# The third feed-forward of a gated cross-attention stack rewritten: router logits computed in the attention before it, 32-wide gather and scatter, 16-key scores

## The chip, the cores and the metric

One core of one Trainium2 chip. The metric is device time in microseconds, before: 1591.86, the median of three runs (1590.14 to 1592.84). PE is the tensor engine (PEld its weight loads), DVE the vector engine, ACT the scalar engine, POOL GpSimd, SP the engine that issues the transfers.

## The reference

Four layers over x of 32 sequences of 128 tokens by 128 features; each adds a gated cross-attention and then a gated feed-forward. The change touches the third layer. Its attention (16 heads of 64, softmax over 128 context tokens and a null key) is computed as before. Its feed-forward is a small transformer block over 15 chosen tokens of each sequence:

```python
weights = (x @ router_w)[..., 0] + router_b[0]          # x: layer-normed input
topv, topi = jax.lax.top_k(weights, k)                  # k = 16
sel_mask = weights > topv[:, -1]                        # 15 tokens
x_sel, pos_sel, w_sel, m_sel = ... gathered at sort(topi[:, :15])
hn = rmsnorm(x_sel, ln1)
q, kk, v = rope(heads(hn @ wq)), rope(heads(hn @ wk)), heads(hn @ wv)   # 16 heads of 8
a = softmax(q @ kk.T / sqrt(8) + m_sel)                 # 15 x 15 per sequence and head
x1 = x_sel + (a @ v) @ wo
x2 = x1 + gelu(rmsnorm(x1, ln2) @ w1) @ w2
out = zeros.at[sel_idx].set(x2 * w_sel) + x * (1 - sel_mask)
```

## The kernel before, in words

All 32 sequences stay in SBUF as `K.x` (128 tokens on partitions, 32 x 128 numbers each). Every stage is a block in which each engine has its own instruction list in a fixed order, held together by semaphores; a block begins when all engines have left the one before.

**The third attention** (`layer2_attention`, lines 1754 to 2192) walks over the sequences b = 0 to 31, in two halves of 8 heads. Per half: PE makes the scores (line 1898), DVE takes maxima (L1983) and subtracts them (L1989), ACT takes exponentials (L2108), DVE sums them (L1997), POOL multiplies by the reciprocals (`weigh`, L2164), PE transposes and multiplies by the values. DVE also copies the values of the next product out of PSUM (L2004), and PE's output projection (L1929) waits for that copy. Between these, DVE has 54 `fold_step`s, which prepare the fourth feed-forward's weights: two multiplications (L2049, L2050) and an addition (L2052) of 128x256, all in SBUF, two steps in each of the iterations b = 0 to 26, one before the second half's maxima and one at the end. POOL also does the next sequence's normalisation (L2157) and two small steps for the layer norm of the output (L2171, L2175).

**The third feed-forward** (`layer2_ffn`, lines 2197 to 2614) begins after that. DVE normalises all 32 sequences at once, multiplies by the router's row and sums (L2492 to L2497, each 128x4096), finds the 15 best tokens (up to L2531), and makes `sel`, for each sequence a 128x16 one-hot matrix (L2534). PE gathers by 32 products with the 128x128 normalised rows as weights and 16 columns of `sel` moving (L2325), the same for a table of cosines, sines and router weights (L2327), and turns the result back. Eight sequences make a group of 128 rows: queries, keys and values are projected (L2343), rotated on DVE, and the attention is done per group as if the 8 sequences were one of 128 keys: a mask (`block`, `off_block`) takes out foreign keys. That is 16 units of 4 heads; in each, PE makes 128x512 scores (L2365), DVE scales and masks, takes maxima and subtracts (L2582, L2586, L2588), ACT takes exponentials (L2432), PE turns (L300), ACT copies (L353), PE multiplies by values (L311), DVE normalises (L362, L364). Meanwhile POOL spreads the keys of each head (L2459), pads the selection to 128 columns per sequence (L2463), and applies the kept part of x in two passes of 128x4096 (L2467, L2470). Then come output projection (L2377), normalisation (to L2599), transposition (L2388), the two layers of the feed-forward (L2393, L2398), and the scatter: 32 products with 128x128 weights (L2408), in turns with DVE's addition to x and the statistics (L2609, L2613).

## Time and profile before

The profiled execution took 1591.58 us by the same clock as the runs, and its instructions span 1589.8 us.

| engine | busy us | share of the span |
|---|---|---|
| PE | 1403.3 | 88% |
| DVE | 1128.6 | 71% |
| ACT | 703.7 | 44% |
| POOL | 565.8 | 36% |

The third attention lies at 518 to 1088.6 us of the span, the third feed-forward at 1089 to 1261.6 us, the fourth layer behind it. In the forty slices of the profile page, PE is busy for nine tenths or more in nearly all of the attention, and for 2 to 9 tenths in the feed-forward, where the clock granted to PE is also lower than elsewhere. A busy share is an average over stages, so the stage is read by its windows and its order in time.

### The profile page before, as it was taken

The numbers are of one execution on the slowest core, as the hardware profiler recorded it, in microseconds if no ns is written. First come the engines' busy times: TensorE is split into PE (matmuls) and PEld (weight loads), VectorE is DVE, ScalarE is ACT, GpSimd is POOL, SyncE is SP. The second block draws the span as 40 slices with busy tenths as digits, with TensorE's granted clock in tenths as the row PEclk, the third lists the DMA queues.
The fourth block names the chain that finished last, engine by engine and source line by source line (L and its number), as shares of the span: only waits on it lengthen the run. The fifth ranks groups of instructions, "written<-read, shape, count | busy, mean of one in ns | idle before, by whom it ended". The sixth has DMA issues, their size and how long they took to land. (4 is left out here: it accounts for less than half of the span.)

```text
span 1589.8 us, 28955 instructions
## 1 busy us (share of the span) xinstructions
PE 1403.3 (88%) x11121; PEld 1047.0 (66%) x11129; DVE 1128.6 (71%) x2365; ACT 703.7 (44%) x1093; POOL 565.8 (36%) x544
## 2 busy tenths in 40 slices
PE   2999979999999799999999999992787598988888
PEld 2666647776665678878888888871665455555556
DVE  5677757777787588888888888766376467777632
ACT  1666634454342244444444444441032256666634
POOL 2344346433333333333333433332073234344230
PEclk9999979999999899999999999997575879999989
DMA  6242114231232100100000110000000000000001
GB/s 183 85 131 77 58 56 158 108 108 28 59 78 55 44 21 21 38 21 24 21 22 34 41 45 24 5 1 9 1 0 1 7 9 11 10 12 10 3 20 33
DMA packets 58695, 66.51 MB, mean 42 GB/s; under 512 B 8330, under 2 KB 45940, under 8 KB 58308
## 3 DMA queue, kind: packets, MB, share of 16 engines
q1 hardware_dynamic: 57296, 64.18, 13.3%
q8 instruction: 89, 1.46, 0.4%
q10 hardware_dynamic: 1268, 0.53, 0.1%
q14 instruction: 42, 0.34, 0.1%
HBM read 62.08 MB, written 2.49 MB: 41 GB/s over the span
## 5 line engine op out<-in xcount | busy, mean ns | idle before, releaser
L2164 POOL TENSOR_TENSOR l_exp<-l_exp,l_rec 128x1024 f32<-128x1024 f32 x64 | 121.5, 1899 | 366.9 <-DVE l_rec L1999 366.9
L1858 PE MATMUL J<-l_ctxT,w_wkv 128*128 128x128 f32 x1024 | 124.5, 280 | 8.2 <-DMA l_ctxT<-in_ctxT 8.2
L1858 PEld LDWEIGHTS J<-l_ctxT,w_wkv 128*128 128x128 f32 x1024 | 118.4, 194 | 12.1 <-issue 8.4
L1871 PE MATMUL J<-w_wkv,l_ctxT 128*128 128x512 f32 x256 | 120.6, 593 | 0.0
L1997 DVE TENSOR_REDUCE l_rec<-l_exp 128x8 f32<-128x1032 f32 x64 | 78.6, 1228 | 49.3 <-ACT l_exp L2108 49.3
L1983 DVE TENSOR_REDUCE l_top<-S 128x8 f32<-128x1024 f32 x64 | 78.0, 1219 | 30.6 <-PE S L1898 30.4
L2811 ACT COPY l_expT<-T 128x1024 f32<-128x1024 f32 x64 | 64.8, 1012 | 61.1 <-PE T L2710 61.1
L2710 PE MATMUL T<-w_ident,l_exp 128*128 128x128 f32 x512 | 70.9, 283 | 23.7 <-ACT l_exp L2806 23.7
L2710 PEld LDWEIGHTS T<-w_ident,l_exp 128*128 128x128 f32 x512 | 58.6, 145 | 47.3 <-ACT l_exp L2806 47.3
L2103 ACT COPY l_qT<-J 128x512 f32<-128x512 f32 x64 | 37.6, 587 | 112.3 <-PE J L1886 112.3
L2094 ACT ACTIVATE l_kT<-J,l_neg_nullk 128x512 f32<-128x512 f32 x64 | 43.5, 680 | 90.8 <-PE J L1858 90.8
L1989 DVE TENSOR_TENSOR l_exp<-S,l_top 128x1024 f32<-128x1024 f32 x64 | 77.9, 1218 | 0.0
L2108 ACT ACTIVATE l_exp<-l_exp 128x1032 f32<-128x1032 f32 x64 | 68.2, 1065 | 20.1 <-DVE l_exp L1989 19.3
L1918 PEld LDWEIGHTS O<-l_expT,l_vals 128*64 128x64 f32 x1024 | 54.6, 136 | 33.6 <-ACT l_expT L2112 29.8
L1886 PEld LDWEIGHTS J<-l_xnT,w_wq 128*128 128x128 f32 x512 | 64.7, 192 | 16.3 <-issue 14.8
L1918 PE MATMUL O<-l_expT,l_vals 128*64 128x128 f32 x1024 | 70.0, 279 | 5.7 <-ACT l_expT L2112 5.7
L2116 ACT ACTIVATE l_attnT<-O,w_nullv 128x512 f32<-128x512 f32 x64 | 44.0, 688 | 68.9 <-PE O L1918 68.9
L1179 PEld LDWEIGHTS O<-w_w,m_hidden 128*128 128x128 f32 x512 | 64.5, 192 | 15.2 <-issue 13.5
L1898 PE MATMUL S<-l_kT,l_qT 64*128 64x128 f32 x1024 | 74.4, 285 | 0.0
L624 DVE TENSOR_REDUCE l_top<-S 128x8 f32<-128x1024 f32 x32 | 39.2, 1225 | 48.2 <-PE S L533 48.2
L1898 PEld LDWEIGHTS S<-l_kT,l_qT 64*128 64x128 f32 x1024 | 62.1, 187 | 11.5 <-issue 11.4
L1886 PE MATMUL J<-l_xnT,w_wq 128*128 128x128 f32 x512 | 67.8, 275 | 1.0 <-ACT l_qT L2103 0.7
(438 smaller groups left out, 3603.0 us busy)
## 6 DMA issues: line engine op xcount, KB each, us to landing
m_spread<-m_kept SPq DMA_DIRECT2D x32, 512.0 KB, 5.6
l_ctxT<-in_ctxT SPq DMA_DIRECT2D x64, 128.0 KB, 3.1
m_spread<-m_kept SPq DMA_DIRECT2D x32, 256.0 KB, 5.0
l_fold_w<-in_up_w SPq DMA_DIRECT2D x9, 512.0 KB, 4.1
l_fold_w<-in_down_w SPq DMA_DIRECT2D x9, 512.0 KB, 3.8
ctx<-in_ctx SPq DMA_DIRECT2D x8, 512.0 KB, 5.0
x<-in_x SPq DMA_DIRECT2D x4, 512.0 KB, 7.3
l_mask_bc<-in_mask_BxS_fk SPq DMA_DIRECT2D x4, 512.0 KB, 6.0
```

The lines of the kernel that those rows point to most:

```text
L1858: m = nc.tensor.matmul(K.J[:, i, t * P:(t + 1) * P], K.w["wkv2"][:, j, f:f + P], ctxT[:, b % 4, j, :], start=(j == 0), stop=(j == 1))
L1871: m = nc.tensor.matmul(K.J[:, 0, :], ctxT[:, b % 4, j, :], K.w["wkv2"][:, j, f:f + 512], start=(j == 0), stop=(j == 1))
L1886: m = nc.tensor.matmul(K.J[:, 1, t * P:(t + 1) * P], K.w["wq2"][:, t + HALF * i, :], xnT[:, b % 2, :], start=True, stop=True)
L1898: m = nc.tensor.matmul(K.S[:, e, t * P:(t + 1) * P], qT[own, b % 2, HALF * i + t, :], kT[own, b % 2, HALF * i + t, :], start=True, stop=True)
L1918: m = nc.tensor.matmul(K.O[own, i, t * P:(t + 1) * P], vals[:, b % 2, HALF * i + t, own], expT[:, HALF * e + t, :], start=True, stop=True)
L1983: nc.vector.tensor_reduce(top[:, s, :], grid, AX.X, ALU.max).then_inc(max_ready, 1)
L1989: nc.vector.tensor_tensor(exp[:, s, :, 0:P], grid, bc(top[:, s, :].unsqueeze(2), [P, NT, P]), ALU.subtract)\
L1997: nc.vector.tensor_reduce(rec[:, s, :], exp[:, s, :, :], AX.X, ALU.add).then_inc(sum_ready, 1)
L2108: nc.scalar.activation(exp[:, u % 2, :, :], exp[:, u % 2, :, :], ACT.Exp, scale=scale).then_inc(exp_ready, 1)
L2164: nc.gpsimd.tensor_tensor(exp[:, s, :, 0:P], exp[:, s, :, 0:P], bc(rec[:, s, :].unsqueeze(2), [P, NT, P]), ALU.mult)\
L2710: m = nc.tensor.transpose(K.T[:, i // 4, (i % 4) * P:(i % 4 + 1) * P], exp[:, u % 2, i, :], ident[:, :])
L2811: nc.scalar.copy(expT[:, u % 2, :, :], K.T[:, :, :].rearrange("p a (h k) -> p (a h) k", k=P)).then_inc(turned_copied, 1)
```

## The change

In the attention, POOL computes the normalised rows of sequences 0 to 27 into the first half of `K.ctx` and multiplies them by the router's row (two instructions per sequence, after `weigh(b, 0)`, from b = 6), and one power per four sequences; DVE adds four aggregations and one addition per four sequences (b = 5, 9, ..., 29) and one sum of 128x512 per four sequences (b = 10, 14, ..., 30, and one after the loop). The feed-forward does sequences 28 to 31 only. There, the selection `sel2` has 32 columns per sequence, of which 16 are filled according to the sequence's parity, so that two neighbours accumulate into one strip of 32 partitions, and the gather uses it as weights. The keys of each head are kept in `kz` for 16 heads (9 made by DVE, 7 by ACT), the scores are 256 columns per sequence (16 heads of 16 keys), the softmax is done in two halves of two groups, the values are spread into block-diagonal 128x64 matrices (`vblk`). The kept part of x is one ACT instruction per sequence (`keep_rows`), with a scale and a shift, and the scatter uses 32 partitions at a time and eight PSUM banks. The diff at its core, sixteen columns outdented, unchanged code mostly left out:

```diff
--- before.py
+++ after.py
+def router_moments(t):
+    v.wait_ge(parts_done, G4 * t + G4)
+    for k in range(G4 * t, G4 * t + G4):
+        m = nc.vector.bn_aggr(K.moments[:, k, :], K.st6[:, k, :])
+    m.then_inc(moments_done, 1)
+    v.wait_ge(moments_done, t + 1)
+    own = slice(G4 * t, G4 * t + G4)
+    nc.vector.tensor_scalar(K.var[:, own], K.moments[:, own, 1], EPS_LN, None, ALU.add).then_inc(router_var, 1)
+
+def router_logits(t):
+    own = slice(G4 * t, G4 * t + G4)
+    v.wait_ge(router_product, G4 * t + G4)
+    nc.vector.tensor_reduce(K.logits[:, own], product[:, t % 2, :, :], AX.X, ALU.add).then_inc(router_sum, 1)
 
 def fold_step(m):
     k, r, o = fold_place(m)
...
         centre(b - 1)
+    if b > 2 and b % G4 == 1:
+        router_moments(b // G4 - 1)
+    if b > 8 and b % G4 == 2:
+        router_logits(b // G4 - 2)
...
     if 2 * b + 2 == fold_before(2 * BUTTERFLY_STAGES):
         fold_back(K.w["down_rows"][:, :, :], fold_rows[:, 0:1, :], 2 * b + 2)
         v.wait_ge(folded_back, 2)
+router_logits(TURNS4 - 2)
 finish(NB - 2)
...
 pool.wait_ge(prepared, 3)
+pool.wait_ge(K.w_loaded[5], K.w_count[5])
 
...
     need(pool, x_done, b - 1)
     nc.gpsimd.tensor_tensor(xb[:, b % 2, :], K.x[:, b, :], gbias[:, :], ALU.add).then_inc(xb_ready, 1)
+
+def router_scale(t):
+    own = slice(G4 * t, G4 * t + G4)
+    pool.wait_ge(router_var, t + 1)
+    nc.gpsimd.tensor_tensor(K.rstd[:, own], K.var[:, own], K.neg_half[:, own], ALU.pow).then_inc(router_rstd, 1)
+
+def router_rows(k):
+    pool.wait_ge(router_rstd, k // G4 + 1)
+    nc.gpsimd.tensor_scalar(K.ctx[:, k, 0:D], K.x[:, k, :], K.moments[:, k, 0:1], K.rstd[:, k:k + 1],
+                            ALU.subtract, ALU.mult).then_inc(router_xn, 1)
+    pool.wait_ge(router_xn, k + 1)
+    need(pool, router_sum, k // G4 - 1)
+    nc.gpsimd.tensor_tensor(product[:, k // G4 % 2, k % G4, :], K.ctx[:, k, 0:D], K.w["router2"][:, :], ALU.mult)\
+        .then_inc(router_product, 1)
...
     weigh(b, 0)
+    if b > 5:
+        if b % G4 == 2:
+            router_scale(b // G4 - 1)
+        router_rows(b - 6 if b < NB - 2 else 2 * b - 36)
+        if b >= NB - 2:
+            router_rows(2 * b - 35)
 residual(NB - 1)
...
 pe.wait_ge(event["table"], 1)
+pe.wait_ge(event["selected"], 1)
+for g in range(NG):
+    for par in range(2):
+        for j in range(4):
+            b = GB * g + 2 * j + par
+            nc.tensor.matmul(K.T[32 * j:32 * j + 32, g // 2, XT * (g % 2):XT * (g % 2) + D], sel2[:, par, b // 2, :],
+                             K.ctx[:, b, 0:D], start=(par == 0), stop=(par == 1))
+    for par in range(2):
+        for j in range(4):
+            b = GB * g + 2 * j + par
+            m = nc.tensor.matmul(K.T[32 * j:32 * j + 32, g // 2, XT * (g % 2) + D:XT * (g % 2) + XT], sel2[:, par, b // 2, :],
+                                 tab[:, b, :], start=(par == 0), stop=(par == 1))
+m.then_inc(event["gathered"], 1)
+for i, par, first, end in ((0, 0, 0, 1), (1, 1, 0, 1), (2, 0, 1, 2), (3, 0, 2, 16), (3, 1, 1, 16)):
+    m = nc.tensor.matmul(K.O[:, par, 32 * first:32 * end], maskr[:, i, :], sel2[:, par, first:end, :], start=True, stop=True)
+m.then_inc(event["half_masked"], 1)
+pe.wait_ge(event["rows_kept"], 1)
+for g in range(NG):
+    m = nc.tensor.transpose(K.S[:, 0, g * P:(g + 1) * P], xt[:, g, 0:D], ident[:, :])
+m.then_inc(event["rows_turned"], 1)
+for par in range(2):
+    for g in range(NG):
+        m = nc.tensor.transpose(K.J[:, g // 2, P * (2 * (g % 2) + par):P * (2 * (g % 2) + par) + P],
+                                sel2[:, par, 4 * g:4 * g + 4, :], ident[:, :])
+m.then_inc(event["sel_turned"], 1)
+pe.wait_ge(event["folded"], 1)
+pe.wait_ge(event["xsT"], 1)
+pe.wait_ge(event["half_kept"], 1)
+for g in range(NG):
+    nc.tensor.matmul(qkv_banks[g][:, 0:3 * D], xsT[:, g * P:(g + 1) * P], wqkv[:, :], start=True, stop=True)\
+        .then_inc(event["projected"], 1)
+pe.wait_ge(event["kept_scales"], 1)
+for g in range(NG):
+    for par in range(2):
+        for j in range(4):
+            b = GB * g + 2 * j + par
+            m = nc.tensor.matmul(K.S[32 * j:32 * j + 32, 1, SEL * g:SEL * g + SEL], half2[:, par, b // 2, :],
+                                 sel2[:, par, b // 2, SEL * par:SEL * par + SEL], start=(par == 0), stop=(par == 1))
+def spread_values(g):
+    pe.wait_ge(event["qkv_scaled"], NG)
+    pe.wait_ge(event["repeated"], 1)
+    for i in range(GB):
+        n = GB * g + i
+        if i % 4 == 0:
+            need(pe, event["blocked_v"], n // 4 - 3)
+        m = nc.tensor.matmul(v_banks[n // 4 % 4][:, P * (n % 4):P * (n % 4) + P], rep[:, i, :], qkv[:, g, 2 * D:3 * D],
+                             start=True, stop=True)
+        if i % 4 == 3:
+            m.then_inc(event["v_spread"], 1)
+
+spread_values(0)
+spread_values(1)
+pe.wait_ge(event["roped"], 1)
+pe.wait_ge(event["selT2"], 1)
+for g in range(NG):
+    m = nc.tensor.transpose(K.J[:, 1, g * P:(g + 1) * P], rope[:, g, H:2 * H, :], ident[:, :])
+m.then_inc(event["k_turned"], 1)
+for g in range(NG):
+    m = nc.tensor.transpose(K.J[:, 0, g * P:(g + 1) * P], rope[:, g, 0:H, :], ident[:, :])
+m.then_inc(event["q_turned"], 1)
+spread_values(2)
+spread_values(3)
+pe.wait_ge(event["masked_k"], H)
+pe.wait_ge(event["qT2"], 1)
+pe.wait_ge(event["mask_ready"], 1)
+for g in range(NG):
+    for par in range(2):
+        for j in range(4):
+            b = GB * g + 2 * j + par
+            m = nc.tensor.matmul(K.S[32 * j:32 * j + 32, g // 2, 256 * (g % 2):256 * (g % 2) + 256], qT2[:, b, :],
+                                 kz[:, :, SEL * b:SEL * b + SEL], start=(par == 0), stop=(par == 1))
+    if g % 2:
+        m.then_inc(event["scores"], 1)
+pe.wait_ge(event["blocked_v"], 8)
+for g in range(NG):
+    if g % 2 == 0:
+        pe.wait_ge(event["probabilities"], g // 2 + 1)
+    for half in range(2):
+        m = nc.tensor.transpose(K.T[:, g // 2, P * (2 * (g % 2) + half):P * (2 * (g % 2) + half) + P],
+                                prob[:, g, HH * half:HH * half + HH, :], ident[:, :])
+    if g % 2:
+        m.then_inc(event["prob_turned"], 1)
 for b in range(NB):
+    if b % 16 == 0:
+        pe.wait_ge(event["probT"], b // 16 + 1)
+    for half in range(2):
+        m = nc.tensor.matmul(K.J[64 * half:64 * half + 64, 0, SEL * b:SEL * b + SEL], vblk[:, b, half, :],
+                             probT[:, b // GB, half, SEL * (b % GB):SEL * (b % GB) + SEL], start=True, stop=True)
+m.then_inc(event["attended"], 1)
...
+for half in range(2):
+    for g in (2 * half, 2 * half + 1):
+        for par in range(2):
+            for j in range(4):
+                own = slice(32 * j, 32 * j + 32)
+                at = P * (2 * (g % 2) + par)
+                m = nc.tensor.matmul(back_banks[4 * half + j][:, at:at + P], selT2[own, g, par, :], x1[own, g, :],
+                                     start=True, stop=True)
+                if g % 2 and par:
+                    m.then_inc(event["scattered"], 1)
...
+def keep_rows(first, end):
+    act.wait_ge(event["kept_scales"], 1)
+    for b in range(first, end):
+        nc.scalar.activation(K.x[:, b, :], K.x[:, b, :], ACT.Identity, bias=keep_shift[:, b:b + 1],
+                             scale=keep_scale[:, b:b + 1]).then_inc(event["x_kept"], 1)
+
+act.wait_ge(event["half_masked"], 1)
+nc.scalar.copy(half2[:, :, :, :].rearrange("p a b s -> p a (b s)"), K.O[:, :, :]).then_inc(event["half_kept"], 1)
+act.wait_ge(event["rows_turned"], 1)
+nc.scalar.copy(xsT[:, :], K.S[:, 0, :]).then_inc(event["xsT"], 1)
+act.wait_ge(event["sel_turned"], 1)
+nc.scalar.copy(selT2[:, :, :, :].rearrange("p (a g) two t -> p a (g two t)", a=2), K.J[:, :, :]).then_inc(event["selT2"], 1)
 act.wait_ge(event["rs1"], 1)
 for g in range(NG):
+    act.wait_ge(event["projected"], g + 1)
     nc.scalar.mul(qkv[:, g, :], qkv_banks[g][:, 0:3 * D], rs[:, g:g + 1]).then_inc(event["qkv_scaled"], 1)
+keep_rows(0, 8)
+act.wait_ge(event["k_turned"], 1)
+nc.scalar.copy(kT[:, :], K.J[:, 1, :]).then_inc(event["kT"], 1)
+act.wait_ge(event["cleared"], 3)
 act.wait_ge(event["q_turned"], 1)
+for par in range(2):
+    m = nc.scalar.copy(by_parity(qT2[:, :, :], par)[:, :, SEL * par:SEL * par + SEL],
+                       by_parity(K.J[:, 0, :].rearrange("p (b s) -> p b s", s=SEL), par))
+m.then_inc(event["qT2"], 1)
+act.wait_ge(event["kT"], 1)
+for h in range(7):
+    nc.scalar.mul(kz[:, h, :], kT[:, :], K.w["head8"][:, h:h + 1]).then_inc(event["masked_k"], 1)
+keep_rows(8, 16)
+for half in range(2):
+    own = slice(2 * half, 2 * half + 2)
+    act.wait_ge(event["shifted"], half + 1)
+    nc.scalar.activation(prob[:, own, :, :], prob[:, own, :, :], ACT.Exp).then_inc(event["exp"], 1)
+for half in range(2):
+    own = slice(2 * half, 2 * half + 2)
+    act.wait_ge(event["prob_turned"], half + 1)
+    nc.scalar.copy(probT[:, own, :, :].rearrange("p g two t -> p (g two t)"), K.T[:, half, :]).then_inc(event["probT"], 1)
+keep_rows(16, 24)
+act.wait_ge(event["attended"], 1)
+nc.scalar.copy(attnT[:, :], K.J[:, 0, :]).then_inc(event["attnT"], 1)
+keep_rows(24, NB)
...
+own = slice(LAST, NB)
+nc.gpsimd.memset(sel2[:, :, :, :], 0.0).then_inc(event["cleared"], 1)
+nc.gpsimd.memset(qT2[:, :, :], 0.0).then_inc(event["cleared"], 1)
+nc.gpsimd.memset(pad[:, :], 0.0).then_inc(event["cleared"], 1)
+pool.wait_ge(event["variances"], 1)
+nc.gpsimd.tensor_tensor(K.rstd[:, own], K.var[:, own], K.neg_half[:, own], ALU.pow).then_inc(event["rstd"], 1)
...
+for b in range(LAST, NB):
+    m = nc.vector.bn_aggr(K.moments[:, b, :], K.st6[:, b, :])
+link(m)
+link(nc.vector.tensor_scalar(K.var[:, last], K.moments[:, last, 1], EPS_LN, None, ALU.add))
+tell("variances")
 v.wait_ge(K.w_loaded[5], K.w_count[5])
 v.wait_ge(loaded, 32)
-link(nc.vector.tensor_tensor(xn[:, :, :], K.x[:, :, :], bc(K.mean[:, :].unsqueeze(2), [P, NB, D]), ALU.subtract))
-v.wait_ge(event["rstd"], 1)
-link(nc.vector.tensor_tensor(xn[:, :, :], xn[:, :, :], bc(K.rstd[:, :].unsqueeze(2), [P, NB, D]), ALU.mult))
-link(nc.vector.tensor_tensor(big[:, :, :], xn[:, :, :], bc(K.w["router2"][:, :].unsqueeze(1), [P, NB, D]), ALU.mult))
-link(nc.vector.tensor_reduce(wr[:, :], big[:, :, :], AX.X, ALU.add))
-link(nc.vector.tensor_scalar(wr[:, :], wr[:, :], K.w["router2_b"][:, 0:1], None, ALU.add))
-tell("router")
...
+link(nc.vector.tensor_copy(rep[:, :, :].rearrange("p i (h k) -> p i h k", k=SEL),
+                           bc(K.w["ident"][:, :].rearrange("p (i k) -> p i k", k=SEL).unsqueeze(2), [P, GB, HH, SEL])))
+tell("repeated")
...
+places = K.S[:, 0, :].rearrange("p (b s) -> p b s", s=SEL)
+for par in range(2):
+    m = nc.vector.tensor_scalar(sel2[:, par, :, SEL * par:SEL * par + SEL], by_parity(places, par),
+                                K.w["token"][:, 0:1], None, ALU.is_equal)
+link(m)
+tell("selected")
 link(nc.vector.tensor_tensor(rest[:, :], wr[:, :], K.S[:, 1, 0:NB], ALU.is_le))
+link(nc.vector.scalar_tensor_tensor(out=rest[:, :], in0=rest[:, :], scalar=K.tg[:, 6:7], in1=K.rstd[:, :],
+                                    op0=ALU.mult, op1=ALU.mult))
+nc.vector.tensor_scalar(keep_scale[:, :], rest[:, :], 1.0, None, ALU.add)
+link(nc.vector.scalar_tensor_tensor(out=keep_shift[:, :], in0=rest[:, :], scalar=-1.0, in1=K.moments[:, :, 0],
+                                    op0=ALU.mult, op1=ALU.mult))
+tell("kept_scales")
+link(nc.vector.tensor_scalar(wqkv[:, :], K.w["wqkv2"][:, :], K.w["ln1"][:, 0:1], None, ALU.mult))
+tell("folded")
 v.wait_ge(event["gathered"], 1)
+link(nc.vector.tensor_copy(xt[:, :, :].rearrange("p (a g) r -> p a (g r)", a=2), K.T[:, :, 0:2 * XT]))
+tell("rows_kept")
...
+def block_values(n):
+    v.wait_ge(event["v_spread"], n + 1)
+    nc.vector.tensor_tensor(vblk[:, 4 * n:4 * n + 4, :, :].rearrange("p b half (h d) -> p (b half) h d", d=HD),
+                            v_banks[n % 4].rearrange("p (a h d) -> p a h d", h=HH, d=HD),
+                            bc(K.w["head16b"][:, :].unsqueeze(1).unsqueeze(3), [P, 8, HH, HD]), ALU.mult)\
+        .then_inc(event["blocked_v"], 1)
+
+for i in range(4):
+    block_values(i)
+v.wait_ge(event["kT"], 1)
+for h in range(7, H):
+    nc.vector.tensor_scalar(kz[:, h, :], kT[:, :], K.w["head8"][:, h:h + 1], None, ALU.mult).then_inc(event["masked_k"], 1)
+for i in range(4, 8):
+    block_values(i)
+for half in range(2):
+    g = 2 * half
+    own = slice(g, g + 2)
+    v.wait_ge(event["scores"], half + 1)
+    for i in range(2):
+        m = nc.vector.scalar_tensor_tensor(out=prob[:, g + i, :, :],
+                                           in0=K.S[:, half, 256 * i:256 * i + 256].rearrange("p (h k) -> p h k", h=H),
+                                           scalar=float(HD) ** -0.5, in1=bc(madd[:, g + i, :].unsqueeze(1), [P, H, SEL]),
+                                           op0=ALU.mult, op1=ALU.add)
+    link(m)
+    link(nc.vector.tensor_reduce(best[:, own, :], prob[:, own, :, :], AX.X, ALU.max))
+    link(nc.vector.tensor_tensor(prob[:, own, :, :], prob[:, own, :, :],
+                                 bc(best[:, own, :].unsqueeze(3), [P, 2, H, SEL]), ALU.subtract))
+    tell("shifted")
+for half in range(2):
+    own = slice(2 * half, 2 * half + 2)
+    v.wait_ge(event["exp"], half + 1)
+    link(nc.vector.tensor_reduce(total[:, own, :], prob[:, own, :, :], AX.X, ALU.add))
+    link(nc.vector.reciprocal(total[:, own, :], total[:, own, :]))
+    link(nc.vector.tensor_tensor(prob[:, own, :, :], prob[:, own, :, :],
+                                 bc(total[:, own, :].unsqueeze(3), [P, 2, H, SEL]), ALU.mult))
+    tell("probabilities")
...
+v.wait_ge(event["x_kept"], NB)
+for half in range(2):
+    for j in range(4):
+        i = 4 * half + j
+        to = K.x[:, 16 * half:16 * half + 16, :].rearrange("p (g j two) d -> p j g two d", g=2, j=4)[:, j, :, :, :]
+        v.wait_ge(event["scattered"], i + 1)
+        nc.vector.scalar_tensor_tensor(out=to, in0=back_banks[i].rearrange("p (g two d) -> p g two d", g=2, two=2),
+                                       scalar=K.tg[:, 6:7], in1=to, op0=ALU.mult, op1=ALU.add).then_inc(x_done, 1)
+    v.wait_ge(x_done, 4 * half + 4)
+    for b in range(16 * half, 16 * half + 16):
+        nc.vector.bn_stats(K.st6[:, b, :], K.x[:, b, :])
```

## Rows read from the trace of the kernel before

**Rows 1.** Windows of the stage: length, busy time per engine, granted clock, transfers.
```profile
1089.00:1123.00 34.00, 2.71 (x5) 1.26 (x5) 26.62 (x45) 1.60 (x3) 5.44 (x1) 0.52 0.04 11
1123.00:1159.00 36.00, 34.48 (x224) 31.17 (x224) 9.86 (x17) 4.44 (x8) 1.65 (x2) 0.59 0.00 1
1159.00:1229.00 70.00, 53.60 (x231) 39.00 (x232) 53.17 (x80) 18.96 (x34) 42.27 (x22) 0.67 0.00 1
1229.00:1262.00 33.00, 24.30 (x147) 19.00 (x145) 16.61 (x47) 8.76 (x14) 1.01 (x1) 0.91 0.00 1
```

**Rows 2.** Timeline, head of the stage: start, duration, idle before and its releaser.
```profile
1093.32 4.43 DVE L2492 TENSOR_TENSOR f_xn<-x,mean 128x4096 f32<-128x4096 f32 x1 [1.83 <-DMA f_maskr<-in_L_ffn_attention_mask]
...
1118.40 0.18 DVE L2531 TENSOR_TENSOR f_limit_diag<-f_top,w_ident 32x32 f32<-32x32 f32 x1
...
1121.06 0.75 DVE L2534 TENSOR_SCALAR f_sel<-S,w_token 128x512 f32<-128x512 f32 x1 [2.49 <-PE S L2320]
```

**Rows 3.** Timeline, gather to the end of the stage.
```profile
1123.19 13.84 PE L2325 MATMUL J<-f_sel,f_xn 128*128 128x16 f32 x64 [2.16 <-DVEq L2486]
...
1149.16 0.69 DVE L2563 TENSOR_TENSOR f_part<-f_qkv,f_tabs 128x512 f32<-128x512 f32 x1 [3.22 <-ACT f_qkv L2422]
...
1228.28 2.08 PE L2377 MATMUL J<-w_wo,f_attnT 128*128 128x128 f32 x8 [0.68 <-ACT f_attnT L2436]
...
1233.92 0.69 DVE L2599 TENSOR_TENSOR f_sq<-f_xs,f_rs 128x512 f32<-128x512 f32 x1 [1.19 <-POOL f_rs L2472]
...
1236.41 0.60 PE L2388 MATMUL J<-w_ident,f_sq 128*128 128x128 f32 x4
...
1249.00 0.75 DVE L2609 SCALAR_TENSOR_TENSOR x<-S,tg,x 128x512 f32<-128x512 f32 x1 [1.39 <-PE S L2408]
...
1260.70 0.87 DVE L2613 BATCH_NORM_STATS2 st<-x 128x6 f32<-128x128 f32 x4
```

**Rows 4.** Groups by line inside the stage: busy us, mean ns of one, idle before.
```profile
L2588 DVE TENSOR_TENSOR f_masked<-f_masked,f2a_max 128x512 f32<-128x512 f32 x16 | 27.2, 1698 | 0.6
...
L2319 PE MATMUL S<-f_place_diag,ones_f 32*128 32x512 f32 x2 | 2.1, 1136 | 6.7 <-DVEq L2486 6.7
...
L2327 PE MATMUL O<-f_sel,f_tab 128*9 128x16 f32 x64 | 1.9, 188 | 0.0
...
L2472 POOL TENSOR_TENSOR f_rs<-f_ms,neg_half 128x4 f32<-128x4 f32 x1 | 1.0, 1015 | 25.7 <-DVEq L2486 25.7
...
L2515 DVE TENSOR_SCALAR f_w<-w_w,w_ln 128x512 f32<-128x512 f32 x1 | 0.5, 485 | 0.0
```

**Rows 5.** Timeline of the attention, iterations 16 to 19.
```profile
815.26 0.82 DVE L2049 TENSOR_TENSOR l_fold_rows<-w_up_rows,l_fold_w 128x256 f32<-128x256 f32 x1
...
823.44 1.50 DVE L2049 TENSOR_TENSOR l_fold_rows<-w_up_rows,l_fold_w 128x256 f32<-128x256 f32 x1
...
824.16 0.97 PEld L1898 LDWEIGHTS S<-l_kT,l_qT 64*128 64x128 f32 x16 [0.17 <-issue]
...
841.35 0.97 PEld L1898 LDWEIGHTS S<-l_kT,l_qT 64*128 64x128 f32 x16 [0.17 <-issue]
...
842.84 0.83 DVE L2056 COPY w_up_rows<-l_fold_rows 128x1024 f32<-128x1024 f32 x1
...
859.40 0.97 PEld L1898 LDWEIGHTS S<-l_kT,l_qT 64*128 64x128 f32 x16 [0.17 <-issue]
```

**Rows 6.** Groups by line outside the stage.
```profile
L2721 PE MATMUL O<-l_expT,l_vx 128*32 128x128 f32 x1024 | 41.9, 282 | 0.1
...
L1918 PEld LDWEIGHTS O<-l_expT,l_vals 128*64 128x64 f32 x1024 | 54.6, 136 | 33.6 <-ACT l_expT L2112 29.8
...
L1886 PE MATMUL J<-l_xnT,w_wq 128*128 128x128 f32 x512 | 67.8, 275 | 1.0 <-ACT l_qT L2103 0.7
```

**Rows 7.** Timeline of the attention's second iteration: POOL and DVE side by side.
```profile
550.79 0.97 POOL L2157 TENSOR_SCALAR l_xn<-x,mean,rstd 128x128 f32<-128x128 f32 x1
...
551.12 0.56 DVE L2052 TENSOR_TENSOR l_fold_rows<-l_fold_rows 128x256 f32<-128x256 f32 x1
```

296 lines of the change are left out of this document (86 added, 210 removed).

## The prediction

> **What bounds the kernel now.** I read first the busy shares (PE 88%, but 99 to 100% through the third attention), then the windows of the third feed-forward. It lasts from 1089 to 1262 us, 173 us, and PE is busy for 115 of them at a low clock: in the four windows the granted clock is 0.52, 0.59, 0.67 and 0.91 [rows 1]. The reader is to see that no engine fills this stage: DVE leads in the first and third window, PE in the second. It is a chain of hand-overs, so what counts is each link's length, read from the timeline.
>
> The head: DVE waits for the mask's transfer until 1093.3, then makes four passes of 4.4 us over all 32 sequences (17.8 us), and the places are spread and compared at 1121.1 [rows 2]. The gather begins at 1123.2 and takes 13.8 us; projected rows are ready at 1149.2; the attention lasts until the output projection begins at 1228.3; the second norm is at 1233.9 + 0.7, but its transposes only at 1236.4, since PE is turning padded selections; the scatter begins just before 1249.0 and DVE's last statistics end at 1261.6 [rows 3]. In the attention part DVE's 128x512 subtraction has a mean of 1.70 us over 16, while like ones take 0.69: it waited out POOL's work on the same memory [rows 4]. POOL is nearly idle in the new stage, so that wait goes.
>
> **The new stage, link by link.** The sum starts from the span's zero, as the old attention ends at 1088.6.
>
> 1. Router. The start at 1093.3 stays (the mask's transfer). Angles begin there (0.85 us), then POOL's power must be there: two POOL fills of 128x1024, not in this trace, bounded by 0.1 and 1.9 us each; I take 1.0 and the power of 128x4 at 1.0 [rows 4], which is done by then; at 1.9 each it costs 1.5. Four normalisations of 128x128 at 0.34, product and sum of 128x512 at 0.72, an addition of 0.27: 3.0, so logits at 1097.3. Remaining angles 1.5, the copy for `rep` of 128x1024 at 0.85 (a copy of that size took 0.83 [rows 5]), and the unchanged search of 3.3: 1103.0, against 1118.6. Spreading is unchanged at 2.5, two comparisons 0.85: gather from 1106.5. Old 1123.2: 16.7 gained.
>
> 2. Gather. 64 passes with 32 columns of weights and 128 moving. The fourth layer has that shape, four strips in turn, at 41.9/1024 = 0.041 us a pass at full clock [rows 6]; I allow 0.041 to 0.082: 2.6 to 5.2. If strips do not overlap, it is 0.132 x 64 = 8.5 at full clock (67.8/512 for a full pass), twice that at half. 64 passes for the table: 1.9/64 = 0.029 with 9 columns of weights [rows 4], up to 0.05: 1.9 to 3.2. I take 7.5: 1114.0. The mask's rows stream 928 columns twice and three short blocks; 512 columns took 1.03 at half clock, so 4.8, or 2.8 at full; 4.3. Twelve transposes 2.4. Projection, eight passes of 384, 0.38 to 0.77 each: 4.8. Scaling 0.7. Scaled rows at 1126.2, old 1149.2: 23.0 gained. ACT's two copies of 128x1024 (1.0 each) and DVE's copy and squares lie beside PE here; without that cover they would cost 2.
>
> 3. To the scores. Now 64 tiny passes for the mask stand ahead of DVE's rotation, because DVE waits for `masked` first: 64 x 0.04 = 2.6 less the scaling's 0.7, plus 0.3; that is a wait added, and the rotation (4.35), PE's key transposes and ACT's are all queued behind. Rotated at 1132.8. Spreading the values, 64 full passes at 0.132, lies beside the rotation and the head masks; cold it costs 1 to 2. Keys: transposed and copied by 1134.6. DVE has four `block_values` (2.85) and nine head copies at 0.49 [rows 4] to 1140.1, ACT seven at 0.6 to 1139.8. Scores: 64 passes of 256 columns, 0.082 to 0.164: 5.2 to 10.5, without overlap 17 to 34; I take 6.5: 1146.7.
>
> 4. Softmax. Per half: two scalings 0.84, maximum and subtraction 1.45; the first half is hidden behind the scores, the second ends at 1149.0; sums, reciprocals, products 1.65 per half: 1152.3. Turn and copy 1.1: 1153.4. Values: 128 passes, weights of 64 columns, 16 moving. Weight loads of 64 columns took 54.6/1024 = 0.053 [rows 6]; at half clock 0.107: 6.8 to 13.7; I take 9.5: 1162.9. By the Trainium skill ("TensorEngine Tiling (Array Packing)", Instruction Overhead) a matmul has some 60 cycles of overhead, and tiling should not be taken from a dimension that is already small. An estimate by that page is 3.2 us at full clock and 6.4 at half for the 128; the rows' 6.8 and 13.7 are above both, and I go by the rows.
>
> 5. To the end. Copy 0.7 and, as before, 6.35 from the output projection to the second norm: 1170.0. Then at once the transposes, with nothing of PE's ahead of them. From these to the scatter it was 11.3 [rows 3], at clock 0.91; I add 2 for a lower one (at most 5): 1183.3. Scatter: DVE's work is as before, 8 x 0.75 + 32 x 0.22 = 13.0 plus two waits; the first bank is whole only after 26 passes (1.6, at most 5): 14.8, so 1198.1. Twenty-odd hand-overs of about 0.1 that I left out: 1200.6. Against 1261.6 the stage gains 61.0. The kept part of x (32 ACT instructions of 0.28, 9 us) lies in ACT's idle time.
>
> **The third attention pays.** PE is full there, but it is tied to DVE: the output projection starts 0.12 after the values' copy, in every iteration. The price of being late shows once: after a fold's copy of 0.83 at 842.8, scores to scores took 18.05 (841.35 to 859.40) against 17.19 before (824.16 to 841.35): DVE's delay passes on nearly one to one [rows 5]. So each added piece needs cover.
>
> DVE's: per four iterations, five small instructions (0.75) or a sum (0.72), all before the fold step at the iteration's end. That step's first product takes 1.50 where an undisturbed one takes 0.39: it waits for POOL's `weigh`, and neither aggregations nor sums wait for POOL. So 1.1 us of cover, and they cost nothing; uncovered, 11 x 0.75 = 8.
>
> POOL's: two instructions per sequence (0.80 and at most that), after `weigh(b, 0)`, with some 5 us idle before the next `weigh`, so no queue behind them. But DVE's fold step is there then: its first product (0.82 [rows 5]) ends 0.28 after `weigh`, its second product and sum follow while POOL now works. What does a POOL normalisation cost a DVE operation on SBUF? The nearest rows: POOL's of 0.97 ran over DVE's sum at 551.1, which took 0.56 instead of 0.42, so 0.14 lost [rows 7]. The other end is a full block, 0.8 + 0.5 = 1.3. The 21 iterations 6 to 26 have a fold step there; in five a power (1.0, no large operand) comes first and the rows come too late to disturb. 0.14 x 16 = 2 to 1.3 x 21 = 27. I take 0.3 in each of the 16, twice the row, as two pairs can meet: 5 us. From b = 27 there is no fold step, and the last sum fits before `finish(30)`, which waits for POOL's power.
>
> The Trainium skill ("SBUF — State Buffer", SBUF: two separate sides) speaks against this placement: whichever of a GpSimd operation and a VectorE one with two SBUF inputs starts first holds the shared ports for its whole instruction. By that rule POOL's normalisation, in the queue since `weigh` ended, goes next and holds up the second product. It is the first rival below.
>
> **Sum.** 1591.6 (the profiled execution's own time, 0.3 below the runs' median) - 61.0 + 5 = 1535.6.
>
> **Rivals.**
>
> A. POOL's rows block the folds. Each of the 16 iterations loses what is left of the 0.8 normalisation after the first product's release and the queue, 0.9 in all: 14.4 in place of 5, so 1545; with the product's block too, 27, 1558. For: the 1.50 and 1.70 us of waiting above. Against: the one row with a normalisation shows 0.14. 0.2.
>
> B. PE stays cold and strips do not overlap: gather +9, mask and projection +3, scores +12, values +4, tail +3: 31, so 1567. For: clock 0.52 to 0.67 in these windows [rows 1] and much smaller matmuls now. Against: 0.041 in the fourth layer. 0.06.
>
> C. Stage shorter, all PE terms at the warm end (gather 3, scores 1.3, values 2.7, projection 1.8, tail 2), no hand-over loss (2.5) and the attention paying 2: 1519 to 1522. 0.12.
>
> D. Slower than before: the attention's gain of work becomes its bound. If POOL's two rows and DVE's fold step exclude each other in both directions, `weigh` comes late too, and each of the 26 iterations from b = 6 loses the rows' 1.3 and DVE's wait of 1.3: 2.6 x 26 = 68, more than the 61 gained: 1599. It decides from 2.35 us an iteration. Against: 5 us of idle time before each `weigh`. 0.03.
>
> E. The new sums and aggregations are not covered, +8: 1544; inside the first case.
>
> **How the numbers follow.** My forecast (1524 to 1548, with E) has 0.59. A measurement tells 0.2% from no change here. Range: low C's end at 1519, high A's full block: 1519 to 1560. Faster 0.96 (all but D and a sliver), same 0.01, slower 0.03.
>
> **What would show it.** Gather beginning 16 to 18 us earlier relative to the attention's end; 7 to 8 us for it; scores in 5 to 10; 107 to 115 us for the stage; DVE's sums in the stage undisturbed. In the attention: 17.4 us from scores to scores in iterations 6 to 26 (rival A 18.0), 17.1 behind; the fold's second product at 0.41 still, and its first at the iteration's end shorter than 1.50 where a sum precedes it. Wrong would be: a stage above 125 us, or an attention longer by over 15.

## The result and the profile after

The changed kernel takes 1518.59 us (median of 4 runs, 1517.04 to 1519.45), the kernel before 1592.35 in the runs beside it (1590.14 to 1594.77): ratio 0.9535, 95% interval 0.9519 to 0.9552, 74 us less. I had forecast 1535.6 with a range of 1519 to 1560. The direction was right, the size was not: the time is 17 us below the forecast and 0.4 below the range.

The profiled execution took 1518.9 (span 1517.1, clock 0.952). The windows of the stage, which answer to [rows 1] (length, then busy time of PE, PEld, DVE, ACT and POOL with counts, granted clock, transfers):

```profile
1094.00:1112.00 18.00, 2.71 (x5) 1.26 (x6) 10.63 (x44) 1.60 (x3) 2.88 (x4) 0.50 0.08 20
1112.00:1124.00 12.00, 11.65 (x214) 9.25 (x216) 3.93 (x11) 4.53 (x7) 1.01 (x1) 0.79 0.01 3
1124.00:1135.00 11.00, 8.78 (x102) 8.30 (x90) 10.15 (x20) 8.40 (x19) 0.00 (x0) 1.00 0.01 1
1135.00:1147.00 12.00, 5.61 (x72) 3.42 (x72) 10.31 (x19) 6.53 (x13) 0.00 (x0) 0.88 0.00 1
1147.00:1161.00 14.00, 9.27 (x138) 8.69 (x136) 2.73 (x5) 7.33 (x18) 1.01 (x1) 0.50 0.01 1
1161.00:1175.00 14.00, 11.14 (x44) 6.66 (x44) 1.32 (x3) 4.26 (x6) 0.00 (x0) 0.75 0.00 1
1175.00:1189.00 14.00, 2.07 (x64) 1.88 (x64) 12.06 (x42) 0.00 (x0) 0.00 (x0) 0.74 0.00 0
```

The reader is to see two things. PE is busy for 51 us of these 95, against 115 of 173 before. And the clock is not high: in the first and the fifth window it is 0.50, half speed (1.2 GHz), and only one window is at 1.00. So the short stage is not due to a PE at full clock; PE simply has much less to do.

The links of the stage, from its timeline (start, duration, line, idle before):

```profile
1093.74 0.29 DVE L2037 BATCH_NORM_STATS2 st<-x 128x6 f32<-128x128 f32 x1
...
1112.02 1.08 PE L2368 MATMUL T<-ctx,f_sel 128*32 128x128 f32 x16 [1.20 <-DVEq L2566]
1112.85 0.43 PE L2373 MATMUL T<-f_tab,f_sel 128*32 128x9 f32 x16
...
1116.41 2.73 PE L2377 MATMUL O<-f_sel,f_maskr 128*128 128x32 f32 x10
...
1123.52 0.74 PE L2399 MATMUL S<-f_sel,f_half 128*32 128x16 f32 x64
...
1135.37 3.66 PE L2434 MATMUL S<-f_kz,f_qT 128*32 128x256 f32 x64 [1.50 <-ACT f_kz L2520]
...
1147.18 7.02 PE L2451 MATMUL J<-f_probT,f_vblk 128*64 128x16 f32 x128
...
1154.88 2.08 PE L2456 MATMUL J<-w_wo,f_attnT 128*128 128x128 f32 x8 [0.69 <-ACT f_attnT L2532]
...
1161.32 1.12 PE L2460 MATMUL O<-w_ident,f_sq 128*128 128x128 f32 x4 [4.36 <-DVEq L2566]
...
1163.11 6.18 PE L2465 MATMUL S<-f_xsT,f_w 128*128 128x512 f32 x8 [0.67 <-ACT f_xsT L2535]
```

The attention ends at 1094.03 (the first row's end). The gather, which took 13.84 in [rows 3], begins 18.0 later and is through after 4.45 (four groups of 32 passes; one stands here); all 64 score passes take 3.66 and 64 mask passes 0.74. The scatter begins at 1175.37 and the last statistics end at 1188.45. The stage lasts 94.4 us, against 173.0. Most of the difference is the attention within it: from the rotation's start to the output projection 79.1 us before (1149.16 to 1228.28 in [rows 3]) and 30.1 now (1124.76 to 1154.88). No run takes the parts of this rewrite out one by one, so how the 49 us divide among them is not shown.

From first to last, measured at the same points of both traces: ahead of the third attention's second iteration -0.5, its iterations 1 to 31 +2.0, from the last iteration's first score to the last statistics +4.0 (27.81 against 23.86), the stage -78.6, what follows +0.4; together -72.7, the difference of the spans. So the third attention pays 6.0, near the 5 that I gave it, but two thirds of that stand where I had priced nothing (in a second profiled execution, e10, the tail is only 1.3 longer than before, and the sum 3.4). The rest of the error is the stage: 94.4 where my links gave 112.0.

### The profile page after: what moved, and what is told of

It reads as the page before. It is cut to its first block and busy times, and to the rows that moved or that the text cites. A ratio compares the mean times of both kernels' runs of the same rounds, so it can differ in the third digit from the quotient of the medians.

```text
span 1517.1 us, 28941 instructions
## 1 busy us (share of the span) xinstructions
PE 1344.9 (89%) x11139; PEld 999.9 (66%) x11139; DVE 1077.6 (71%) x2357; ACT 702.0 (46%) x1099; POOL 568.7 (37%) x588
## 3 DMA queue, kind: packets, MB, share of 16 engines
q1 hardware_dynamic: 57440, 64.18, 14.1%
HBM read 62.09 MB, written 2.49 MB: 43 GB/s over the span
## 5 line engine op out<-in xcount | busy, mean ns | idle before, releaser
L2005 DVE TENSOR_REDUCE l_rec<-l_exp 128x8 f32<-128x1032 f32 x64 | 78.6, 1228 | 48.0 <-ACT l_exp L2135 48.0
L2135 ACT ACTIVATE l_exp<-l_exp 128x1032 f32<-128x1032 f32 x64 | 68.2, 1065 | 19.7 <-DVE l_exp L1997 18.5
L1894 PEld LDWEIGHTS J<-l_xnT,w_wq 128*128 128x128 f32 x512 | 64.7, 192 | 16.3 <-issue 14.8
L737 POOL TENSOR_TENSOR l_kz<-l_kT,l_head 128x512 f32<-128x512 f32 x32 | 33.3, 1040 | 98.0 <-ACT l_kT L681 98.0
```

What stands on the lines that cost most here:

```text
L1894: m = nc.tensor.matmul(K.J[:, 1, t * P:(t + 1) * P], K.w["wq2"][:, t + HALF * i, :], xnT[:, b % 2, :], start=True, stop=True)
L2005: nc.vector.tensor_reduce(rec[:, s, :], exp[:, s, :, :], AX.X, ALU.add).then_inc(sum_ready, 1)
L2135: nc.scalar.activation(exp[:, u % 2, :, :], exp[:, u % 2, :, :], ACT.Exp, scale=scale).then_inc(exp_ready, 1)
```

## Experiments

Totals can't be compared to 2 us: the first score of the third attention's iteration 1, with the same code ahead of it, comes anywhere between 548.4 and 554.0 in the twelve profiled executions. So small effects are read from distances inside one trace: **loop** is the third attention from the first score of iteration 1 to that of iteration 31, **tail** from there to its last statistics, **stage** from these to the stage's last statistics.

| kernel | loop | tail | stage | time, median |
|---|---|---|---|---|
| before | 515.5 | 23.9 | 173.0 | 1592.4 |
| changed | 517.5 | 27.8 | 94.4 | 1518.6 |
| changed, again (e10) | 517.6 | 25.2 | 94.3 | 1517.7 |
| e1, router in the stage | 515.2 | 23.9 | 111.5 | 1529.6 |
| e2, strip by strip | 517.5 | 26.4 | 103.4 | 1529.0 |
| e3, idle matmuls in the stage | 517.5 | 27.8 | 87.4 | 1511.8 |
| e4, POOL's form | 520.0 | 26.5 | 93.5 | 1521.6 (one run) |
| e5, power earlier | 516.7 | 26.7 | 93.8 | 1517.6 |
| e7, idle matmuls in the tail | 517.6 | 24.1 | 94.7 | 1522.7 |
| e8, order of the head | 517.7 | 25.6 | 93.5 | 1519.4 |
| e6, all four | 516.5 | 24.1 | 88.5 | 1508.3 |
| e9, all four, mended | 516.3 | 24.1 | 82.9 | 1505.5 |

**Do the strips of PE work side by side? (e2)**

```
-  for par in range(2):
-      for j in range(4):          # j: strip of 32 output rows
+  for j in range(4):              # all passes of a strip together
+      for g in range(NG):
+          for par in range(2):
...
```

> Same passes, other order: in gather, mask, scores and scatter all passes into one strip of 32 output rows stand together, so that two passes in a row never go to different strips except at three places. Theory 1 (the four strips of PE work side by side, which made the terms smaller than I took them): a gather pass of 128 columns goes from 0.067 to 0.107 or more at the same clock (+1.3 to 2), a score pass of 256 columns from 0.057 to 0.107 or more (+3.2 to 5), the scatter from 2.1 to 3.5 or more; the time 1523 to 1527. Rival (the passes are short for another reason, and order is nothing): each group keeps its length within 10% and the time stays within 0.1% of 1518.6.

Groups of e2 inside the stage (busy us, mean ns of one, idle before; f32, two passes for each product):

```profile
L2436 PE MATMUL S<-f_kz,f_qT 128*32 128x256 f32 x64 | 8.2, 382 | 1.5 <-ACT f_kz L2521 1.5
L2368 PE MATMUL T<-ctx,f_sel 128*32 128x128 f32 x64 | 7.6, 321 | 1.2 <-DVEq L2567 1.2
...
L2400 PE MATMUL S<-f_sel,f_half 128*32 128x16 f32 x64 | 1.9, 184 | 0.0
L2374 PE MATMUL T<-f_tab,f_sel 128*32 128x9 f32 x64 | 1.9, 178 | 0.0
```

and the same groups of the changed kernel:

```profile
L2368 PE MATMUL T<-ctx,f_sel 128*32 128x128 f32 x64 | 4.3, 417 | 1.2 <-DVEq L2566 1.2
L2434 PE MATMUL S<-f_kz,f_qT 128*32 128x256 f32 x64 | 3.7, 380 | 1.5 <-ACT f_kz L2520 1.5
...
L2373 PE MATMUL T<-f_tab,f_sel 128*32 128x9 f32 x64 | 1.7, 207 | 0.0
```

Theory 1 holds, and the price is above what I expected of it: the 64 score passes take 8.17 instead of 3.66, at clock 1.00 in both, and the whole gather 8.94 instead of 4.45. The mean of one score pass is the same, 382 and 380 ns; what changes is how many run at a time.

The starts of single passes show the size: in the changed kernel four score passes, one to each strip, start within 0.02 of each other, and the next four 0.22 after them. In e2 two passes into one strip start 0.22 apart, also where the second writes another place in PSUM, so it is not the accumulation that holds them; only the last passes of a strip run beside the first of the next. So four strips in turn take the time of one, and the totals differ by less than four because e2 still overlaps where the strips change.

The stage is 9.0 longer and the time 10.4 (ratio to before 0.9611, 0.9595 to 0.9627), above my 1523 to 1527. The 64 mask passes go from 0.74 to 1.90, so the overlap counts even for 16 columns. The scatter's PE time went from 2.07 to 6.77 and cost nothing: DVE's additions and statistics end 13.1 after the scatter's start in both. The Trainium skill says in "TensorEngine Tiling (Array Packing)", Key Properties, that different tiles can load weights and multiply in parallel; e2 agrees, with a factor of 2.2 for the scores. The gather's 2.0 is not at one clock: it ran at 0.50 in the changed kernel, and for more than half of its length at 1.00 in e2.

**Is the router's move worth what I said, and what does it cost the attention? (e1, e4, e5)**

```
-  if b > 2 and b % G4 == 1: router_moments(...)     # DVE, attention
-  if b > 8 and b % G4 == 2: router_logits(...)
...
-  router_scale(...); router_rows(...)               # POOL, attention
+  big = kz[...]                                     # DVE, head of the stage: all 32
```

> The changed kernel with the router taken back out of the third attention: no aggregations, sums, powers or rows there; the whole router (32 aggregations, 32 normalisations of 128x128, product and sum of 128x4096) is DVE's at the head of the stage. Theory 1 (the attention paid about 2 us for the router, all of it as 0.3 us in every fourth iteration): scores to scores is 17.06 and 17.19 in turn again, no 17.49; the head grows by 28 normalisations of 0.28 (7.8), product and sum by 3.7 each and aggregations by 2.5, 17.7 in all: 1518.6 + 17.7 - 2.2 = 1534. Rival (the attention's end came 5.5 us later because of the router's rows, as my forecast had it): the attention ends at 1088.6 again and the time is 1531 or less.

The stage grows by 17.1 (expected 17.7; the gather, which I put 16.7 earlier, begins 18.5 later here), the loop falls by 2.2, and the periods of 17.49 are gone: that part of theory 1 holds. But the time is 1529.6, not 1534, as the tail is 4.0 shorter too. (The profiled execution took 1534.4, but its iteration 1 began 5.1 later than the changed kernel's, so it does not bear theory 1 out.) Theory 1 had overlooked the tail, and the rival was half right: between these two executions the attention pays 6.2 for the router, 2.2 of it in the loop. Of the tail's part only 1.3 comes back in e10.

Where the 2.2 are, the timeline of the changed kernel shows, for an ordinary iteration (7) and for one in four (10):

```profile
659.21 1.90 POOL L2192 TENSOR_TENSOR l_exp<-l_exp,l_rec 128x1024 f32<-128x1024 f32 x1 [4.41 <-DVE l_rec L2007]
660.73 0.66 DVE L2071 TENSOR_TENSOR l_fold_rows<-l_fold_rows,l_fold_w 128x256 f32<-128x256 f32 x1
661.09 1.22 POOL L2212 TENSOR_SCALAR ctx<-x,moments,rstd 128x128 f32<-128x128 f32 x1
661.31 0.41 DVE L2072 TENSOR_TENSOR w_up_rows<-l_fold_rows,l_fold_w 128x256 f32<-128x256 f32 x1
661.76 0.47 DVE L2074 TENSOR_TENSOR w_up_rows<-w_up_rows,l_fold_rows 128x256 f32<-128x256 f32 x1
...
712.79 1.22 POOL L2208 TENSOR_TENSOR rstd<-var,neg_half 128x4 f32<-128x4 f32 x1
...
714.11 0.80 POOL L2212 TENSOR_SCALAR ctx<-x,moments,rstd 128x128 f32<-128x128 f32 x1
714.99 0.45 POOL L2216 TENSOR_TENSOR w_w<-ctx,w_router 128x128 f32<-128x128 f32 x1
715.08 0.40 DVE L1993 TENSOR_SCALAR l_top<-l_top 128x8 f32<-128x8 f32 x1
```

In iteration 7 DVE's second fold product takes its 0.41, and POOL's normalisation 1.22 instead of 0.80: POOL waits, 0.42, one DVE product long. So it is in all 15 such iterations from 7 on. Rival A of the prediction had it the other way round. One thing that the loop pays for shows in iteration 10: the power stands ahead of the rows, they come later, and POOL's product then meets DVE's scaling of 128x8, which takes 0.40 instead of 0.17, in six iterations.

```
-  weigh(b, 0)
   if b > 5 and b % G4 == 2: router_scale(b // G4 - 1)   # e5: power ahead
+  weigh(b, 0)
```

> The changed kernel with one instruction of POOL moved: the power for four router rows stands ahead of weigh in every fourth iteration instead of behind it. Theory 1 (the only thing that the router costs within the attention's loop is that this power, 1.22 us behind weigh, pushes the product of 0.46 onto DVE's scaling of 128x8, which then takes 0.40 instead of 0.17): all six periods of 17.49 become 17.06 to 17.20, the loop from iteration 1 to 31 takes 515.7 instead of 517.5, and DVE's scaling is 0.17 in each; 1.8 less, 1516.8. Rival (the rows as such cost, wherever they are): periods of 17.49 stay. On the attention's last 28 us, where the granted clock fell to 1.2 GHz in the changed kernel and in all three variants with router rows, but not in the kernel before nor in the variant without them: if the rows cause it, it falls again (27.8 us from the last iteration's first score to the last statistics); if it is only a matter of how the work falls in time, it may stay at 2.4 GHz (23.9), and the time is 4 lower still.

```profile
716.54 0.48 DVE L2074 TENSOR_TENSOR w_up_rows<-w_up_rows,l_fold_rows 128x256 f32<-128x256 f32 x1
...
718.18 0.17 DVE L1993 TENSOR_SCALAR l_top<-l_top 128x8 f32<-128x8 f32 x1
```

The scaling is 0.17 in all six, but the periods fall from 17.49 to 17.31 only, and the loop by 0.8 of its 2.0. Part of what is left is the fold's addition, 0.48 beside POOL's normalisation and 0.42 without it. Another part stands in the changed kernel in every fourth iteration, 5 among them:

```profile
634.75 0.84 DVE L2046 TENSOR_SCALAR var<-moments 128x4 f32<-128x4 f32 x1
```

This is the router's own addition, beside `weigh`; a scaling of 128x4 without POOL beside it takes 0.17 (L2707). It puts the fold's second product 0.07 later (17.84 after the iteration's first score, 17.77 before). How the 1.2 that e5's loop still pays against the kernel before divides between the two, and whether there is a third, is not shown. In time e5 is 1517.6 (1515.2 to 1519.2) against 1518.6, not told apart. The first theory named a right instruction but had the whole price on it.

> POOL's normalisation of the router's rows in the third attention (0.80 us, one tensor and two columns of scalars) becomes a product of two tensors of 128x128 (0.46): the mean is not subtracted, so the router's logits are others. In the changed kernel DVE's second fold product (0.41) went first and POOL's normalisation took 1.22 in place of 0.80. Theory 1 (whichever form it has, POOL's queued instruction lets DVE's next one pass): the fold's second product stays at 0.41, POOL's takes 0.46 + 0.41, scores to scores 17.1 to 17.2 as before, 1518. Rival (a POOL instruction with two tensors goes first and holds DVE, one with one tensor does not): DVE's second product 0.8 or more in 20 iterations, each 0.3 to 0.5 longer: 1525 to 1528.

e4 leaves the mean out, so it chooses other tokens; it is there for POOL's and DVE's durations.

```profile
663.72 0.58 POOL L2212 TENSOR_TENSOR ctx<-x,rstd 128x128 f32<-128x128 f32 x1
663.97 0.62 DVE L2072 TENSOR_TENSOR w_up_rows<-l_fold_rows,l_fold_w 128x256 f32<-128x256 f32 x1
664.38 0.52 POOL L2215 TENSOR_TENSOR w_w<-ctx,w_router 128x128 f32<-128x128 f32 x1
664.62 0.57 DVE L2074 TENSOR_TENSOR w_up_rows<-w_up_rows,l_fold_rows 128x256 f32<-128x256 f32 x1
```

Neither theory: POOL's instruction matters, but the wait is shared. POOL's product takes 0.58 (0.40 alone), DVE's 0.62 (0.41 alone), and the second pair 0.52 and 0.57. The loop is 2.6 longer, not 6 to 10. So that DVE passed unharmed in the changed kernel hangs on POOL's instruction there, of the form with one tensor and columns of scalars; e4 changed its length with its form (0.40 for 0.80), and which of the two it is, is not shown. In the prediction I named the Trainium skill, "SBUF — State Buffer" (SBUF: two separate sides), for the rule that whichever starts first holds the shared ports for its whole instruction. Here POOL's record began 0.22 ahead of DVE's (661.09 and 661.31), and POOL was the one that waited.

**What does the clock cost? (e3, e7)**

```
+  def fill(n, bank):
+      for _ in range(n):
+          nc.tensor.matmul(bank, ident[:, :], K.w["w1_2"][:, :], start=True, stop=True)
...
+  fill(8, K.O[:, 1, :])              # e3, one of nine places
   pe.wait_ge(event["probabilities"], g // 2 + 1)
```

> The changed kernel with idle matmuls (identity by 128x512, into a free bank) in PE's waits from the stage's head to the start of the fourth layer: 6, 5 and 1 ahead of the gather, 8 during the softmax, 1, 7 and 2 behind it, 10 between the additions at the end, 7 at the fourth layer's start. Results are not touched. Theory 1 (half of the stage's PE work runs at half clock only because PE idled before it): granted clock 1.00 from the gather on; values 7.0 to about 3.5, output projection 2.1 to 1.1, first feed-forward product 6.2 to 4, gather 4.4 to 3, spreading 2.1 to 1.1, and in the fourth layer's head some 20 us of full PE work at 0.5 shrink by up to 8: 1501 to 1508. Rival (the chip does not grant the clock for such work, or grants it too late): the clock stays at 0.5 in the same windows, the idle matmuls take 1.03 each and overrun their gaps: 1518 to 1535.

```profile
L2460 PE MATMUL J<-f_probT,f_vblk 128*64 128x16 f32 x128 | 3.9, 209 | 0.2 <-ACT f_probT L2544 0.2
...
L2476 PE MATMUL S<-f_xsT,f_w 128*128 128x512 f32 x8 | 3.9, 618 | 0.7 <-ACT f_xsT L2550 0.7
...
L2466 PE MATMUL J<-w_wo,f_attnT 128*128 128x128 f32 x8 | 1.1, 275 | 0.0
```

Those are groups of e3: values 3.9 (7.0 in the changed kernel), first feed-forward product 3.9 (6.2), output projection 1.1 (2.1). The clock is 1.00 from the gather's second half (1118.7) to the stage's end, and the stage is 87.4. The time is 1511.8 (1508.5 to 1517.2; ratio to before 0.9492, 0.9473 to 0.9512), above theory 1's 1501 to 1508 and below the rival's 1518. The spreading of the values, which theory 1 had going from 2.1 to 1.1, stays at 2.05: it had run at full clock before. Two more things held e3 back. An idle matmul took 0.9 at full clock, not the 0.5 I had reckoned, and 8 and 7 of them overran their gaps by 1.7 and 1.5. And the fourth layer's first 20 us stayed at 0.50: PE waited 2.49 for POOL's first normalisation, and the clock fell there, behind 6.3 us of idle matmuls in a row:

```profile
1195.97 0.30 PE L2818 MATMUL O<-w_ident,l_xn 128*128 128x128 f32 x1 [2.49 <-POOL l_xn L2968]
```

```
   turn(b - 1, 1)
   values(b, 0)
+  fill(b, 2)              # e7: last iteration and behind it only
   attend(b - 1, 1)
```

> The changed kernel with idle matmuls in PE's waits of the last attention iteration and behind it alone (five of 128x512 or less a wait, into a free bank). Theory 1 (the attention's last 28 us are 4 longer than before only by the clock, which fell after a PE wait of 2.12): granted clock 1.00 up to the last projection, 23.9 from the last iteration's first score to the last statistics, and 1514.6. Rival (the clock falls for another reason than these waits, or the idle matmuls push work back): 27 or more, 1518 to 1522.

PE in the tail, the changed kernel and then e7:

```profile
1072.25 1.72 PE L1926 MATMUL O<-l_expT,l_vals 128*64 128x128 f32 x16 [2.12 <-ACT l_expT L2139]
1073.90 2.08 PE L1906 MATMUL S<-l_kT,l_qT 64*128 64x128 f32 x16
...
1088.17 3.78 PE L1937 MATMUL J<-w_wout,l_attnT 128*128 128x128 f32 x16 [0.78 <-ACT l_attnT L2143]
```

```profile
1071.99 1.10 PE L1933 MATMUL O<-l_expT,l_vals 128*64 128x128 f32 x16 [0.40 <-ACT l_expT L2153]
1073.01 1.16 PE L1913 MATMUL S<-l_kT,l_qT 64*128 64x128 f32 x16
...
1085.92 2.05 PE L1944 MATMUL J<-w_wout,l_attnT 128*128 128x128 f32 x16
```

The same 16 score passes take 2.08 and 1.16, the last projection 3.78 and 2.05. The tail is 24.1 at clock 1.00, so its 4 us are the clock's: that is shown. The total doesn't show it: the profiled execution took 1515.3, as theory 1 had it, but the four others 1521.4 to 1523.5, so that the median, 1522.7, is above the changed kernel's and in the rival's range. They have no trace, and where their 7 us lie stays open; their mean clock (0.952 to 0.954, against 0.957) lies within what the changed kernel's runs show at 1517 to 1519 (0.952 to 0.957).

Why the clock falls there only with the router's rows is open too. It fell in all seven profiled executions with rows and no idle matmuls in the tail (25.2 to 27.8 us), and in neither of the two without rows (23.9). The PE wait of 2.12 in the last iteration is in all nine, and in e5 the clock outlasted it: it fell only 12 us later, at waits of 0.84 and 1.10. So this wait alone does not decide. The same kernel gave 27.8 and 25.2, so part of it is chance.

**The order of the head, and all edits together (e8, e6, e9)**

```
   # e8, DVE, head of the stage
-  v.wait_ge(loaded, 32)
-  link(pos); link(ang); link(turns); ...
   v.wait_ge(event["rstd"], 1)
   ...
   tell("router")
+  v.wait_ge(loaded, 32)
+  link(pos); link(ang); link(turns); ...
   # POOL: power ahead of the fills of 128x1024
```

> The changed kernel with another order at the stage's head: POOL's power ahead of its two fills, DVE's four normalisations and the logits ahead of the wait for the mask's and positions' transfers and of the angles, and the copy of 128x1024 behind the table. Theory 1 (the head is bound by DVE's waits for the transfer and the power, 2.5 us, and by the 0.7 of the copy): logits at 6.3 instead of 8.5 after the attention's end, gather start at 15.5 instead of 18.0; 1516.1. Rival (the angles, moved behind the logits, only take the place of the wait, and the sines come late for the table): gather start at 17.5 or later, 1518 or more.

```profile
1097.15 1.01 POOL L2544 TENSOR_TENSOR rstd<-var,neg_half 128x4 f32<-128x4 f32 x1 [2.82 <-DVEq L2566]
1098.12 0.95 POOL L2545 MEMSET f_sel<- 128x1024 f32 x1
1098.28 2.37 DVE L2577 TENSOR_SCALAR ctx<-x,moments,rstd 128x128 f32<-128x128 f32 x4 [1.26 <-POOL rstd L2544]
1099.01 0.95 POOL L2546 MEMSET f_qT<- 128x1024 f32 x1
```

The gather begins 16.8 after the attention's end: 1.2 gained, not 2.5. The timeline of e8 shows where the rest went, and it is neither theory: the two fills, now behind the power, run beside DVE's four normalisations, which take 2.37 instead of 1.11. The stage is 0.9 shorter, and the time no less (1519.4).

> All four edits in one: the power ahead of weigh, idle matmuls in the attention's tail, the other order at the head, and idle matmuls through the stage and into the fourth layer, with their number cut where they overran their gaps (5 and 4 instead of 8 and 7, none ahead of the output projection) and 9 instead of 7 at the fourth layer's start. Theory 1 (the parts add): 1.8 + 4 + 2.5 + 7 + 2.5 for the overruns, and up to 8 if the fourth layer's first 20 us no longer run at half clock: 1493 to 1501. Rival (what the earlier work gains is lost again to a wait or a clock that falls elsewhere): 1506 to 1512, no better than the fill alone.

> The four edits together once more, with two places mended that the trace of the last one shows: POOL's two fills of 128x1024 had moved beside DVE's four normalisations, which took 2.37 instead of 1.11, so one now stands ahead of the power and the other behind the weights' scaling; and the clock had fallen in PE waits of 0.7 to 1.3 during the softmax and at the fourth layer's start, so these get idle matmuls too. Theory 1: normalisations 1.11 again, gather from 14.8 after the attention's end (16.0 in the last one, 18.0 in the changed kernel); values in 3.9 instead of 6.3 and output projection in 1.1 instead of 2.1; scores of the fourth layer's head in 1.1 instead of 2.1 each: 1505 - 1.2 - 3.4 - 5 = 1496 in a profiled run, 1498 in the median. Rival (the clock falls there all the same, as the waits for POOL and DVE move): 1503 to 1508.

e6 takes 1508.3 (ratio 0.9476, 0.9463 to 0.9489), its rival's range: the clock fell in the softmax all the same, about PE waits of 0.66 and 1.29, and the values took 6.3:

```profile
1137.32 0.66 PE L2466 MATMUL T<-w_ident,f_prob 128*128 128x128 f32 x4 [0.66 <-DVEq L2594]
1139.27 0.66 PE L2466 MATMUL T<-w_ident,f_prob 128*128 128x128 f32 x4 [1.29 <-DVEq L2594]
```

In e9 one fill stands ahead of the power and one behind DVE's scaling of the weights, and these waits are filled. Its timeline:

```profile
1090.79 0.95 POOL L2574 MEMSET f_sel<- 128x1024 f32 x1 [2.06 <-POOLq L3225]
...
1093.03 1.11 DVE L2609 TENSOR_SCALAR ctx<-x,moments,rstd 128x128 f32<-128x128 f32 x4 [1.27 <-POOL rstd L2576]
```

and its groups:

```profile
L2477 PE MATMUL J<-f_probT,f_vblk 128*64 128x16 f32 x128 | 3.9, 209 | 0.0
...
L2482 PE MATMUL J<-w_wo,f_attnT 128*128 128x128 f32 x8 | 2.1, 441 | 0.7 <-ACT f_attnT L2563 0.7
```

Normalisations 1.11, values 3.9, gather from 15.0; the output projection is still at half clock. The stage is 82.9, 11.5 less than the changed kernel's, and the time 1505.5 (1502.7 to 1508.0; ratio to before 0.9464, 0.9449 to 0.9480). That is not the 1498 of theory 1 but in the rival's range: at the fourth layer's start the clock fell again, to 0.50 from 1192 to 1200 and 0.53 from 1200 to 1210, and what follows the stage is 5.5 us longer than in e6. Its median is the lowest of all, but its interval overlaps e6's; from the changed kernel beside it, 0.8% above, it is told apart:

> The changed kernel once more, unaltered, beside the one above on the same chip: how far two executions and two chips differ. Theory 1 (builds differ by up to 5 us in the layers ahead of the third attention, one build does not): 1517 to 1520, the third attention's first score at 548.8, and the clock falls again in the attention's last 28 us, as in all six variants with router rows and no idle matmuls. Rival (the fall is chance of the execution): 23.9 for these 28 and 1514 to 1515.

1517.7 (1516.1 to 1518.5; ratio 0.9542, 0.9529 to 0.9556), stage 94.3, first score at 549.7: the changed kernel repeats to 1 us, its tail does not (25.2).

## Why the prediction missed

By its own steps, each link from the end of the one before to its own end, forecast and measured; the differences add up but for rounding.

| step | forecast | measured | difference of the link |
|---|---|---|---|
| gather starts | 17.9 | 18.0 | +0.1 |
| gather | 7.5 | 4.45 | -3.1 |
| gather's end to scaled rows | 12.2 | 7.7 | -4.5 |
| scaled rows to rotation's start | 2.2 | 0.5 | -1.7 |
| rotation | 4.35 | 4.3 | -0.1 |
| rotated to scores | 7.3 | 6.3 | -1.0 |
| scores | 6.5 | 3.66 | -2.8 |
| scores' end to values | 6.7 | 8.15 | +1.4 |
| values | 9.5 | 7.0 | -2.5 |
| values' end to second norm's transposes | 7.1 | 7.1 | 0 |
| second norm to scatter | 13.3 | 14.1 | +0.8 |
| scatter to the last statistics | 14.8 | 13.1 | -1.7 |
| hand-overs | 2.5 | 0 | -2.5 |
| stage | 112.0 | 94.4 | -17.6 |

- **Step 1 was right**, to 0.1 us: the head is DVE's chain, and nearly every term of it had a row (POOL's fills had bounds only, and took 0.95 and 0.97). e1 puts the router's move at 17.1 us of stage, for 2.2 of loop and 1.3 to 4.0 of tail.
- **Steps 2 to 4 failed in the price of a small PE pass.** I took 0.041 us for a 128-column pass in four strips from [rows 6] as its price at full clock and doubled it for low clock and for 256 columns. Measured are 0.033 on average for a gather pass at clock 0.50 (1.06 for 32) and 0.057 for a score pass of 256 columns at 1.00. The row is the busy time of groups of 16 passes divided by their number. In the trace of before such a group lasts 0.65, but its passes start in fours 0.11 apart, which is 0.027 a pass; the rest of the 0.041 is the length of the last pass, 0.27, which each group of 16 pays once and the 64 in a row here pay once as well. e2 shows the condition that I had set, that strips overlap, and what it is worth: 9.0 us of stage. That is not part of the miss, as the 0.041 was already of strips in turn. The tiny mask passes, 0.04 in my sum, are 0.012.
- **The values were priced from the wrong side.** 0.053 was the rate of passes that stream 128 columns; I read it as that of loading 64. e3 has 0.031 at full clock and the changed kernel 0.055 at half. An estimate by the Trainium skill's 60 cycles a matmul ("TensorEngine Tiling (Array Packing)", Instruction Overhead) gives 3.2 and 6.4 for the 128 passes; measured are 3.9 and 7.0. I went by the rows, and the page was nearer.
- **Mask's rows, transposes and projection** ran at clock 0.91 to 1.00 after the gather, where I had taken something between the levels: 2.7 for 4.3, 1.6 for 2.4 and 2.8 for 4.8; the link is 4.5 shorter.
- **The hand-overs** were a sum for what I might have left out. The links, measured from start to start, held them already: 2.5 too many.
- **Two links were longer.** The faster scores no longer hid the softmax's first half (DVE's second scaling began 0.9 after the scores' end), 1.4. And the second norm to the scatter ran partly at 0.50 and took 14.1, within what I gave it for that (at most 5).
- **The attention**: its total was about right, 6.0 for 5, but by another sum. The cover held nearly as argued: in iteration 10 the router's sum (0.68) and the fold's first product (0.70) fit into the product's former 1.50, and E did not come. But of the five small instructions the addition did wait for POOL (0.84), against what I wrote, and made DVE 0.07 late in every fourth iteration. For POOL's rows I had 0.3 in each of 16; the loop paid 2.0 in all, of which e5 gave 0.8 back by freeing DVE's scaling in six iterations, which I had not looked at. The clock in the tail, 4.0, was no term of the sum; that the total came out near 5 is luck.
- **Rivals.** A fell in the changed kernel: POOL waited for DVE. B's cold PE came true for half of the stage (0.50 in the windows of the head and of the values), but its strips overlapped, and the sum of its prices never arose. C, at 0.12, was nearest, and largely by luck: its prices for gather and values (4.5 and 6.8) were of full clock, and these took 4.45 and 7.0 at half clock; its stage would be 98.7 and its attention 2 longer, and measured are 94.4 and 6.0, so that two errors nearly cancel against its 1519.

One reading of the rows was wrong without touching the sum: in the third window of [rows 1] PE is as busy as DVE (53.60 and 53.17), so DVE does not lead there.

The range missed because its low end was a case with every PE term at "the warm end" of rows that were themselves too high for long groups of passes.

## What to carry to other kernels

- The busy time of a short group of passes, divided by their number, is an upper bound for a long group: take the distance of the starts. For short passes take both sides apart (columns of the moving side, columns of weights, how many strips in turn), and let the low end of the range go below the row.
- When passes go to different strips, put strips in turn: the order alone was worth 9 us of stage here, but only where PE is what is waited for (the scatter's 6.8 instead of 2.1 cost nothing).
- After a cut like this, read the granted clock again. Half of the new stage ran at half speed because of PE's waits, and idle matmuls in the waits made it 7 us shorter, with 3 lost where they did not end before the wait did.

## What the runs showed of the hardware

- POOL and DVE beside each other: POOL's one-tensor form waited 0.42 for DVE's product; with two tensors each lost about 0.2 (0.58 for 0.40, 0.62 for 0.41). DVE's scaling of 128x8 lost 0.23 to POOL's product. DVE's addition of 128x4 took 0.84 beside `weigh`. Even POOL's fills, which read nothing, cost DVE's four normalisations 1.26 (2.37 for 1.11), while DVE's maxima of 128x1024, which read PSUM, stayed at 1.22 beside POOL's rows, and the router's sum of 128x512, which reads SBUF, at 0.68 beside `weigh`.
- The clock fell from full to half after PE waits of 2.12 and 2.49 behind long full work, and about waits of 0.66 and 1.29 in e6 and of 0.84 and 1.10 in e5; but in e5, e1 and the kernel before it stayed at full behind the same wait of 2.12. In the attention's loop, where PE hardly waits, it did not fall.
- Four strips in turn, at clock 1.00: four 256-column passes every 0.22, as against one every 0.22 into a single strip; on average 0.057 a pass in the changed kernel and 0.128 in e2, where strips meet only at their ends. 16-column passes take 0.012 in turn and 0.030 strip by strip, on average.
- The same instructions ahead of the change took between 548.4 and 554.0 us in different executions, which is more than most of these edits are worth.
